# Attention: the value products of a step as two blocks of 256 queries, between the scores and the maxima

## The edit

Before, a step ran scores 0, maxima 0, scores 1, maxima 1, scores 2 and 3, and then all products of the step before. After, it runs scores 0 and 1, (turn or other work as before), maxima 0, products of queries 0 to 255, scores 2 and 3, maxima 1, products of queries 256 to 511. The first product of a unit (`t == 0`), which opens the accumulation, stays whole and is made at the second place.

```diff
-            def pv(q):
+            def pv(q, side):
                 u, t = q // T, q % T
+                if t == 0 and side == 0:
+                    return
+                cols = slice(side * (HQ // 2), (side + 1) * (HQ // 2)) if t else slice(0, HQ)
                 pe.wait_ge(exp_done, J * (q + 1))
...
                 for j in range(J):
-                    last = nc.tensor.matmul(pv_bank[32 * j:32 * j + 32, :], v_now[:, (u // 2) % 2, t, j, :],
-                                            p_exp[:, q % 2, j, :], start=(t == 0), stop=(t == T - 1))
-                last.then_inc(pv_done, 1)
+                    last = nc.tensor.matmul(pv_bank[32 * j:32 * j + 32, cols], v_now[:, (u // 2) % 2, t, j, :],
+                                            p_exp[:, q % 2, j, cols], start=(t == 0),
+                                            stop=(t == T - 1 and side == 1))
+                if side == 1:
+                    last.then_inc(pv_done, 1)
...
-                if has_scores(s):
-                    scores(s, 0)
-                if has_max(s):
-                    maxima(s, 0)
                 if s == K_TURN - T:
                     taken("memory", 1, 0)
                     turn(-1, bank(0))
                 if has_scores(s):
+                    scores(s, 0)
                     scores(s, 1)
                     if kt == K_TURN:
                         score_bank_free("turn", u)
                         turn(u, score_bank("turn", u))
...
                 if has_max(s):
-                    maxima(s, 1)
+                    maxima(s, 0)
+                if has_pv(s):
+                    pv(s - 1, 0)
                 if has_scores(s):
                     scores(s, 2)
                     scores(s, 3)
+                if has_max(s):
+                    maxima(s, 1)
                 if has_pv(s):
-                    pv(s - 1)
+                    pv(s - 1, 1)
```

## What the kernel has to compute

```python
xn = layernorm(x)                                   # x: 4 x 1024 x 128
# branch 1
probs = softmax(q4 @ k4.T / sqrt(8))                # 16 heads, 1024 x 1024
a_dot = probs @ v4
a_mem = (elu(q) @ memory) / (elu(q) @ memory_norm)
out1  = a_dot * (1 - w) + a_mem * w
# branch 2: q, k, v, o by svd_moe = x @ Wm + experts (top 2 of 8) + bias
attn  = softmax(q @ k.T * 8 ** -0.5)                # 16 heads, 1024 x 1024
out2  = svd_moe_o(attn @ v)
return x + out1 + out2
```

## Where the time went without the edit

| | |
|---|---|
| median of 3 runs | 1478.67 us (1470.85 to 1479.54) |
| profiled execution | 1469.93 us, span 1468.1 us |
| TensorE matmul busy | 1370.2 us (93%) |
| VectorE busy | 1287.4 us (88%) |
| ScalarE busy | 1183.5 us (81%) |
| GpSimd busy | 248.2 us (17%) |
| chain that ended last | PE 71%, DVE 10%, ACT 10%, issue 5% |
| its lines | L811 (products) 31%, L798 (scores) 21%, L783 (maxima) 10%, L635 (exponentials) 8%, L1079 (reductions) 8% |

### One profiled run, no edit

The page is one execution under the profiler, slowest core; times in us unless marked ns, Lnnn a source line. Parts: engine busy times, 40 slices in busy tenths (PEclk is TensorE's granted clock), DMA queues, the critical chain, the costliest instruction groups (busy, mean ns, idle before and its releaser), DMA issues.

```text
span 1468.1 us, 25083 instructions
## 1 busy us (share of the span) xinstructions
PE 1370.2 (93%) x9216; PEld 369.9 (25%) x9216; DVE 1287.4 (88%) x1334; ACT 1183.5 (81%) x2347; POOL 248.2 (17%) x428
## 2 busy tenths in 40 slices
PE   2589999999999999999999999999999999999997
PEld 1222222222222222222222222222222222222222
DVE  5889999888999889988989989988898989999970
ACT  3068888888888789888888878888888878888886
POOL 3150021204201002301321102110430100000001
PEclk8589999999999999999999999999999999999999
DMA  5331222322222233122232213232222222232100
GB/s 153 66 88 41 47 57 53 76 55 51 70 55 54 39 66 75 53 48 52 58 76 56 49 43 76 45 66 55 69 60 47 55 50 53 55 55 50 28 2 15
DMA packets 61854, 83.07 MB, mean 57 GB/s; under 512 B 15012, under 2 KB 32932, under 8 KB 61732
## 3 DMA queue, kind: packets, MB, share of 16 engines
q1 hardware_dynamic: 56256, 67.68, 23.2%
q0 software_dynamic: 3792, 12.59, 3.0%
q10 hardware_dynamic: 1684, 1.20, 0.3%
HBM read 66.21 MB, written 14.68 MB: 55 GB/s over the span
## 4 chain that ended last, share of the span: by engine, by line
PE 71%; DVE 10%; ACT 10%; issue 5%; POOL 2%; DMA 1%; ACTq 1%; SPq 0%; POOLq 0%; DVEq 0%
PE psum L811 31%; PE psum L798 21%; PE psum L783 10%; ACT p_exp L635 8%; DVE neg_max L1079 8%; PE psum L820 4%; PE psum L695 2%; ACT pv_sb L607 1%; PE psum L700 1%; PE psum L725 1%; PE psum L745 1%; DMA max_k<-k_parts 1%; PE psum L827 0%; ACTq L534 0%; DMA bias<-in_b_qkv 0%
## 5 line engine op out<-in xcount | busy, mean ns | idle before, releaser
L1079 DVE TENSOR_REDUCE neg_max<-psum 128x1 f32<-128x1024 f32 x1024 | 1212.7, 1218 | 110.7 <-PE psum L783 97.2
L635 ACT ACTIVATE p_exp<-psum 128x512 f32<-128x512 f32 x2048 | 1073.3, 602 | 189.1 <-PE psum L798 182.6
L798 PE MATMUL psum<-exp_q,exp_k 50*128 50x512 bf16 x2048 | 637.0, 382 | 25.6 <-ACT p_exp L635 8.8
L811 PE MATMUL psum<-p_exp,v_now 128*32 128x512 f32 x4096 | 546.5, 606 | 0.1
L783 PE MATMUL psum<-max_k,max_q 48*128 48x512 bf16 x2048 | 480.3, 389 | 39.5 <-DVE neg_max L1079 22.3
L798 PEld LDWEIGHTS psum<-exp_q,exp_k 50*128 50x128 bf16 x2048 | 145.6, 94 | 626.6 <-ACT p_exp L635 516.1
L783 PEld LDWEIGHTS psum<-max_k,max_q 48*128 48x128 bf16 x2048 | 104.6, 94 | 222.9 <-DVE neg_max L1079 157.6
L811 PEld LDWEIGHTS psum<-p_exp,v_now 128*32 128x32 f32 x4096 | 80.9, 108 | 140.3 <-issue 131.9
L491 POOL TENSOR_TENSOR ctx_all<-heads_sb,sum_inv 128x128 f32<-128x128 f32 x64 | 26.0, 406 | 487.8 <-DVE sum_inv L1086 487.8
L480 POOL CAST top<-neg_max 128x16 bf16<-128x16 f32 x64 | 12.6, 197 | 529.9 <-DVE neg_max L1079 529.9
L820 PE MATMUL psum<-ident,pv_sb 128*128 128x36 f32 x512 | 69.2, 282 | 0.8 <-ACT pv_sb L607 0.8
(11 more groups left out here) (103 smaller groups left out, 415.6 us busy)
## 6 DMA issues: line engine op xcount, KB each, us to landing
max_q<-q_parts SPq DMA_DIRECT2D x64, 192.0 KB
max_q<-q_parts SPq DMA_DIRECT2D x64, 128.0 KB
exp_q<-shift SPq DMA_DIRECT2D x512, 1.0 KB
max_k<-k_parts SPq DMA_DIRECT2D x64, 96.0 KB
exp_q<-q_parts SPq DMA_DIRECT2D x64, 96.0 KB
exp_k<-k_parts SPq DMA_DIRECT2D x64, 96.0 KB
max_q<-q_parts SPq DMA_DIRECT2D x64, 64.0 KB
max_k<-k_parts SPq DMA_DIRECT2D x64, 64.0 KB
```

The costliest lines, as they stand in the source:

```text
L635: nc.scalar.activation(p_exp[:, s % 2, j, :], score_bank("score", J * s + j), ACT.Exp, scale=SCALE).then_inc(exp_done, 1)
L798: nc.tensor.matmul(score_bank("score", n), exp_k[at:at + KX, g % 2, p, kt * 128:(kt + 1) * 128], exp_q[at:at + KX, g % 2, p, half * HQ:(ha ...
L811: last = nc.tensor.matmul(pv_bank[32 * j:32 * j + 32, :], v_now[:, (u // 2) % 2, t, j, :], p_exp[:, q % 2, j, :], start=(t == 0), stop=(t ...
L1079: nc.vector.tensor_reduce(neg_max[:, mu % 2, col:col + 1], max_slot("max", n), AX.X, ALU.max, negate=True).then_inc(ring_free, 1)
```

## Measured

Run time stayed within half a per cent, down by 0.35%.

| | before | after |
|---|---|---|
| median | 1470.65 us (16 runs, 1468.67 to 1479.54) | 1467.32 us (16 runs, 1465.57 to 1468.89) |
| span of the profiled execution | 1468.1 us | 1466.0 us |
| TensorE matmul busy | 1370.2 us | 1359.7 us |
| VectorE busy | 1287.4 us | 1265.4 us |
| ScalarE busy | 1183.5 us | 1198.9 us |

The ratio is 0.9965, with a 95% interval of 0.995 to 0.998: a gain of a third of a per cent, where 3% had been forecast.

The account below looks back on a forecast made before the run. A ring of waits set 2.45 us a plain step; once cut, VectorE's 2.41 us would limit. About 0.11 us on 450 plain steps, 50 us, and nothing on 64 turn steps gave 1425 us, 8 in 10 between 1388 and 1470.

Parts of the forecast that it names:

- ring of waits: Plain steps: products 1.00, first scores 0.33, first exponential 0.60, fourth scores 0.39 us, some 0.1 issue; 2.45 us, cut by the change.
- the term for the steps with extra work: The 64 steps with a turn: win nothing, as its 1.08 us now stands before both slots of maxima.
- as before or a few tenths longer: VectorE's wait in the 64 steps with a turn, with one slot of maxima in hand.
- 450 plain steps that win 0.11 us each: Steps without extra work: 0.04 to 0.18 us won each, about 0.11 us on 450, 50 us.
- The added 0.2 us of TensorE: Products in halves, 0.5 to 0.6 us each: up to 0.2 us more TensorE work a step.
- 2.2 us for TensorE's own step: TensorE after the change: about 2.2 us of work a step, still under VectorE's 2.41 us.
- 0.5 to 0.6 us for a half: Each half of the products: eight matmuls of 256 columns should need 0.5 to 0.6 us.
- The feared 0.8 us a half: Strongest way to slower: short matmuls don't overlap, TensorE about 2.7 us a step, about 1520 us; slower by over 1%: 0.08.
- The limit by VectorE: Steps after the change: four maxima take VectorE 4.81 us, so 2.41 us a step, which becomes the limit.

## Looking back

### Why the prediction was wrong

The forecast was 1425 us (1388 to 1470); measured were 1467.32 us against 1470.65. The direction held, and the time fell just inside a range whose upper end was the time of before; of about 50 us only 3 were won.

**The main cause.** Making the products in two separate halves adds a second trip of TensorE, in each step, out of half-row scores and maxima (two side by side, each on about 50 of the array's 128 rows) into 32-column products and back. Such a trip costs 0.14 us going in (eight short matmuls took 0.57 us alone, sixteen in a row 1.00 us) and 0.10 us coming out (the next pair took 0.32 instead of 0.22 us). In plain steps TensorE had that time to spare: they were paced by a ring of waits (products, scores, exponential, scores) of 2.45 us, the change cut it, and they fell to 2.24 us. In the steps where TensorE itself was the limit before, the trip came on top, and the extra work took up to 0.11 us more in its new place right behind two scores. The turn step, in which TensorE also turns outputs and maxima, rose from 3.19 to 3.54 us, and the last step of a unit, where it holds a task (other extra matrix work, in 48 of the 64 units), from 3.09 to 3.38. That is 36 us lost.

The Trainium skill, TensorEngine Tiling (Array Packing), section Key Properties, states that changing the tiling mode, not only the tile, drains TensorE. The traces fit that, with 0.14 and 0.10 us for the two directions; that a drain is what these times are, no run here shows.

**A second loss** of 14 us lies in steps 1 and 2 of each unit, 5.11 us together before and 5.33 after, and there the trip alone doesn't explain it, since TensorE wasn't the limit: ahead of the products of step 1 it stood idle for 0.64 us in the mean (0.11 before). ScalarE has to copy the last unit's products out of PSUM between its exponentials there, TensorE waits for it, and the unit's first products, which the change left whole and at the end of the step, come after that wait. Some 6 of the 14 us fall in three units in which VectorE and ScalarE have other work. This is read from the traces; no run changed it. In all, some 53 us were won and 50 lost.

**The step that failed** is the term for the steps with extra work. The prediction let the 64 steps with a turn win nothing, with VectorE waiting there "as before or a few tenths longer". The few tenths were named but entered the sum as zero; the steps grew by 0.35 us, 22 us in all, and through TensorE's work, not VectorE's wait. The 48 steps with a task (14 us lost) and steps 1 and 2 (14 us lost) were counted among the 450 plain steps that win 0.11 us each. The added 0.2 us of TensorE was worked out, set only against the slack of a plain step, and forgotten where there was none.

**The ring was read rightly.** The exponential did leave the chain of the plain step, and the forecast of 2.2 us for TensorE's own step and 0.5 to 0.6 us for a half came close to the measured 2.24 and 0.57 us. The feared 0.8 us a half did not come. Its price was low, too: 2.7 us against 2.45 to 2.59 on 450 steps is 50 to 112 us, and the 1520 us given is the lower end.

**The limit by VectorE was read wrongly, to no harm.** The prediction took 2.41 us a step as VectorE's limit, from four reductions in one row of 4.81 us. That row holds a wait of 0.10 us for TensorE, too short to be listed: its reductions start at 713.92, 715.06, 716.37 and 717.51 us. Back to back they stand 1.14 us apart, so 2.28 us a step, before as after (four in 4.62 us). So a plain step won about 0.2 us, not 0.11, but on 272 steps, not 450. That the two products, 53 and 50 us, agree is luck.

**VectorE's wait was not the cause.** It waited 1.15 us at a turn after the change, 0.23 and then 0.52 before. With the products kept whole beside turns and tasks the kernel took 1445.9 us, with that wait as long as it was. With the turn and the tasks moved behind the first slot of maxima, next to the products, it took 1445.4 us, with 0.91 us of wait left and the turn step at 3.34 us. Both take a change of layout out of the steps that TensorE limits, and each gives back 21 to 22 us.

**Neither part wins alone.** Two blocks back to back in the old order: 1472.6 us beside 1471.3. The new order with whole products: 1640.7 us, since the products then stand in a ring of 2.61 us with the exponentials.

Open: whether halving the first products of a unit too, or letting part of them run ahead of the wait for ScalarE, would bring back the 14 us of steps 1 and 2.

### What to carry to other kernels

Price a cut ring step by step: what the cut adds to an engine is free only where that engine waits, and has to be charged in full in each step where it was the limit, above all the rare steps with extra work. Where small matmuls are packed into halves or column groups, keep work of one layout together: put extra full-array work next to the products, and split them only where the split frees something. A row of a timeline without a listed wait can still hold short ones, so read an engine's own pace from neighbouring starts. And when times between marks are compared, check that the same work stands between them.

### What the runs showed of the hardware that was not expected

- Splitting float32 products into twice as many matmuls of half the columns cost nothing while they stayed together: 16 in 1.00 us, as 8 before. A block of 8 apart took 0.57 us.
- A half of the products straight behind the turn, which uses all 128 rows as they do, took 0.57 us, as it did behind half-row maxima, and made the turn step and the next 0.18 us longer.
- Reductions of 128x1024 that last 1.21 us each can start 1.14 us apart: (4.62 - 1.21) / 3 after the change, and 713.92 to 715.06 us before it.
